# The plain attention stages of a two-block transformer kernel run the step of the rotary ones

**Profile.** How to read it: one execution, slowest core, us unless ns; L and a number is a source line. 1 busy time by engine, 2 the same in 40 slices (tenths; PEclk the granted TensorE clock), 3 DMA queues, 4 the chain that set the end, 5 groups by cost and what they waited for, 6 DMA issues and landing times.

```text
span 3533.9 us, 126943 instructions
## 1 busy us (share of the span) xinstructions
PE 3429.8 (97%) x43541; PEld 3080.9 (87%) x43541; DVE 2510.6 (71%) x7586; ACT 2772.6 (78%) x11217; POOL 1984.6 (56%) x1929
## 2 busy tenths in 40 slices
PE   7999999999999999998998999999999999999989
PEld 6888888888888888887987999999999999999989
DVE  5666666666666666666997888888888888888732
ACT  5777777777777777775556888888888888888867
POOL 2444444443333333333448888888888777777832
PEclk9999999999999999999999999999999999999999
DMA  6000000000000000000000000000000000000001
GB/s 150 1 0 0 0 0 0 0 1 26 1 0 0 0 0 0 0 0 22 0 4 4 1 0 0 0 0 0 1 3 2 0 0 0 0 0 0 2 15 34
DMA packets 32990, 23.48 MB, mean 7 GB/s; under 512 B 13088, under 2 KB 29408, under 8 KB 32864
## 3 DMA queue, kind: packets, MB, share of 16 engines
q1 hardware_dynamic: 32863, 21.81, 2.5%
HBM read 17.61 MB, written 4.19 MB: 6 GB/s over the span
## 4 chain that ended last, share of the span: by engine, by line
PE 87%; DVE 6%; issue 4%; ACT 1%; DVEq 1%; POOL 1%; SPq 0%; DMA 0%; ACTq 0%; POOLq 0%
PE bank L1115 14%; PE bank L1116 10%; PE bank L1117 10%; PE bank L1177 7%; PE bank L1292 7%; PE bank L1325 7%; PE bank L1186 7%; PE bank L1334 6%; PE bank L1150 6%; PE bank L1311 5%; PE bank L1163 3%; PE bank L1396 2%; PE bank L1388 2%; DVE kT L1060 1%; PE bank L1108 1%
## 5 line engine op out<-in xcount | busy, mean ns | idle before, releaser
L417 POOL TENSOR_TENSOR probs<-probs,inv_sum 128x1024 f32<-128x1024 f32 (+1 forms) x256 | 472.2, 1844 | 724.0 <-DVE inv_sum L886 724.0
L563 ACT ACTIVATE probs<-bank,neg_max 128x128 f32<-128x128 f32 (+1 forms) x2048 | 718.1, 381 | 24.3 <-DVE neg_max L879 18.6
L659 ACT ACTIVATE probs<-bank,neg_max 128x128 f32<-128x128 f32 (+1 forms) x2048 | 717.6, 384 | 2.3 <-DVE neg_max L984 2.3
L458 POOL TENSOR_TENSOR probs<-probs,inv_sum 128x1024 f32<-128x1024 f32 (+1 forms) x256 | 472.2, 1845 | 157.5 <-DVE inv_sum L992 157.5
L659 ACT ACTIVATION_READ_ACCUMULATOR probs<-bank,neg_max 128x1 f32 x2048 | 466.3, 228 | 0.0
L563 ACT ACTIVATION_READ_ACCUMULATOR probs<-bank,neg_max 128x1 f32 x2048 | 458.2, 224 | 0.0
L448 POOL TENSOR_TENSOR qT<-times_cos,times_sin 128x512 f32<-128x512 f32 x256 | 324.2, 1287 | 135.1 <-DVE times_sin L978 135.1
L977 DVE TENSOR_TENSOR times_cos<-bank,rot_cos 128x512 f32<-128x512 f32 (+1 forms) x512 | 345.6, 675 | 8.8 <-POOL qT L448 6.0
L978 DVE TENSOR_TENSOR times_sin<-bank,rot_sin 128x512 f32<-128x512 f32 (+1 forms) x512 | 345.0, 674 | 0.0
L984 DVE TENSOR_REDUCE neg_max<-bank 128x4 f32<-128x512 f32 (+1 forms) x512 | 340.4, 666 | 5.0 <-PE bank L1292 5.0
L1115 PE MATMUL bank<-h_hi,w_q_hi 128*128 128x256 f32 x1024 | 314.3, 307 | 29.1 <-DVE c_lo L838 14.1
(11 more groups left out here) (136 smaller groups left out, 9606.4 us busy)
## 6 DMA issues: line engine op xcount, KB each, us to landing
out<-x_all SPq DMA_DIRECT2D x64, 64.0 KB, 1.5
ctx_all<-in_ctx SPq DMA_DIRECT2D x1, 2880.0 KB, 35.2
times_cos<-in_L_xcond_q SPq DMA_DIRECT2D x2, 512.0 KB, 5.4
w_o<-in_L_xcond_o_w SPq DMA_DIRECT2D x2, 512.0 KB, 13.1
w<-in_L_xcond_ff_w SPq DMA_DIRECT2D x3, 256.0 KB, 3.1
x_all<-in_x SPq DMA_DIRECT2D x1, 512.0 KB, 4.0
times_sin<-in_L_xcond_k SPq DMA_DIRECT2D x1, 512.0 KB, 5.8
probsT_upper<-in_L_xcond_v SPq DMA_DIRECT2D x1, 512.0 KB, 6.7
```

The costliest lines, as they stand in the source:

```text
L417: pool.tensor_tensor(pg, pg, r, ALU.mult).then_inc(p_ready, 1)
L458: pool.tensor_tensor(pg, pg, r, ALU.mult).then_inc(rp_ready, 1)
L563: last = act.activation(probs[:, g, i, 0:nk], bank[g % 2][:, i * nk:(i + 1) * nk], ACT.Exp, bias=neg_max[:, par, h:h + 1], accum_out=row_s ...
L659: last = act.activation(probs[:, g, i, 0:nk], bank[g][:, i * nk:(i + 1) * nk], ACT.Exp, bias=neg_max[:, par, at:at + 1], accum_out=row_sum ...
```

**Starting point.**

- median of three runs: 3531.78 us
- profiled execution: 3535.68 us, its span 3533.9 us
- TensorE matmuls busy over the span: 97%
- VectorE, ScalarE, GpSimd busy: 71%, 78%, 56%
- chain that ended last: PE 87%, DVE 6%, issue 4%
- one copy of a PSUM bank on VectorE (L898): 0.69 us
- stage 0 and 1 (plain): from the start to about 1655 us
- stage 3 and 4 (rotary): from about 1855 us to the last MLP, which ends the span

**Computes.**

```python
def _attn(x, ctx, Wq, Wk, Wv, Wo, bo, heads):      # block 0, for x (64, 128, 128)
    q = (x @ Wq).reshape(b, n, heads, -1)
    k = (ctx @ Wk).reshape(b, j, heads, -1)
    v = (ctx @ Wv).reshape(b, j, heads, -1)
    sim = jnp.einsum('bihd,bjhd->bhij', q, k) * q.shape[-1] ** (-0.5)
    attn = jax.nn.softmax(sim, axis=-1)
    out = jnp.einsum('bhij,bjhd->bihd', attn, v).reshape(b, n, -1)
    return out @ Wo + bo
h = _ada_ln(x, t, n1_w, n1_b); x = _attn(h, h, q1, k1, v1, o1_w, o1_b, H) + x
h = _ada_ln(x, t, n2_w, n2_b); x = _attn(h, context, q2, k2, v2, o2_w, o2_b, H) + x
h = _ada_ln(x, t, n3_w, n3_b); x = _ff(h, ff_w1, ff_b1, ff_w2, ff_b2) + x
```

**Patch.** The functions for the plain stages go away on all engines, and one `attention` serves both kinds. TensorE has one step for both; ScalarE, VectorE and GpSimd have a `plain_step` and a `rotary_step`. The plain stages now use all eight PSUM banks as the rotary ones do: scores in banks 0 to 3, both transposes and both halves of the attended values in banks 6 and 7. `HEAD, TAIL` of the unrolled steps go from 2, 6 to 4, 8 in all stages, and the third raw weight gets its own place and time of loading.

```diff
-HEAD, TAIL = 2, 6
+HEAD, TAIL = 4, 8
 # TensorE, one step; before (plain stages)
-                    turned(0)
-                    qk(0, 1)
-                    if prev:
-                        attend(*prev, 1 - par, 0, ...)
-                    turned(1)
-                    qk(2)
-                    scores(st, b, slot, 1)
-                    qk(3)
-                    if prev:
-                        attend(*prev, 1 - par, 1, None)
-                    if nxt:
-                        project_v(*nxt, (slot + 1) % SLOTS, 0)
-                        project_v(*nxt, (slot + 1) % SLOTS, 1)
-                    if prev:
-                        project_out(*prev)
-                    if fed:
-                        turn(*fed, par, 6)
-                    if nxt:
-                        scores(*nxt, (slot + 1) % SLOTS, 0)
 # after (both kinds; the rotary stages had this order already)
+                        project_item(*pair, b, par, to, 0)
+                        project_item(*pair, b, par, to, 1)
...
+                        attend(*late, par, 1)
+                        attend(*late, par, 0)
...
+                        project_v(b, slot, 0, pair)
...
+                        turn(*fed, par, 7)
...
+                        project_v(b, slot, 1, pair)
...
+                        project_out(*late)
...
+                        project_item(*pair, b, par, to, 2)
+                        project_item(*pair, b, par, to, 3)
...
+                        turn_probs(*prev, 0, fed)
...
+                        scores(b, slot)
...
+                        turn_probs(*prev, 1, None)
 # scores: all heads of a sequence in one go
+                    for k in range(QT):
+                        for g in range(GROUPS if st["rot"] else 2):
+                            if st["rot"]:
+                                rows, to, at, first, done = slice(HR * g, HR * (g + 1)), g, k // 2, k % 2 == 0, k % 2 == 1
+                            else:
+                                rows, to, at, first, done = slice(DH * g, DH * (g + 1)), 2 * (k // HG) + g, k % HG, True, True
+                            last = pe.matmul(bank[to][:, at * nk:(at + 1) * nk], qT[rows, k, slot, :],
+                                             kT[rows, k, slot, 0:nk], start=first, stop=done)
 # ScalarE, plain stages: before, then after
-                    turned(0, 0)
-                    exps(st, b, par, 0)
-                    qk(0)
-                    exps(st, b, par, 1)
-                    qk(1)
-                    qk(2, 3)
-                    exps(st, b, par, 2)
-                    exps(st, b, par, 3)
-                        modulate(*fed, slot, 6)
-                        copy_v(*nxt, 1 - par, 0)
-                        copy_v(*nxt, 1 - par, 1)
+                        copy_item(pair[0], b, par, to, 1)
+                        modulate_in_place(*fed)
+                        exps(*prev, 1 - par, 2)
+                        exps(*prev, 1 - par, 3)
+                        copy_turned(*prev, 0, 0)
+                        normalize(*ahead, 1 - par)
+                        copy_item(pair[0], b, par, to, 3)
+                        copy_turned(*prev, 1, 1)
+                        exps(st, b, par, 0)
+                        exps(st, b, par, 1)
 # VectorE, plain stages, after
+                        copy_item(pair[0], b, par, to, 0)
+                        group_max(*prev, 1 - par, 2)
+                        copy_attended(*late, 1)
+                        copy_attended(*late, 0)
+                        copy_v(b, par, 0)
+                        sums_inverse(*prev, 1 - par, 0)
+                        group_max(*prev, 1 - par, 3)
+                        copy_v(b, par, 1)
+                        feed(fed, now, b, slot)
+                        add_product(*late, 6)
+                        sums_inverse(*prev, 1 - par, 1)
+                        result_statistics(*late, *entering)
+                        copy_turned(*prev, 0, 1)
+                        copy_item(pair[0], b, par, to, 2)
+                        group_max(st, b, par, 0)
+                        copy_turned(*prev, 1, 0)
+                        group_max(st, b, par, 1)
```

More of the change, by code:

```diff
@@ L257, in parts_at, with raw_source, bank_item, added @@
             return None
[L260 to L266, removed]
+        def raw_source(st, m):
+            return raw_w[m] if m != "v" else first_raw_v if st["s"] == 0 else raw_w["q"]
         def item(st, b, i):
+            return b * QK + ((st["kfirst"] + 2) * QK + i)
+        def bank_item(st, b, i):
+            return b * 2 + ((st["kfirst"] + 2) * 2 + i)
+        def added(st, b, i):
             return b * QK + ((st["rfirst"] + 2) * QK + i)
         def count(st, b, each, i):
[L274 to L279, removed]
+            return b * each + (st["kfirst"] * each + i)
+        def over_attention(eng, st, step):
             if not st["prev"]:
@@ L283, in over_rotary @@
                     step(b, b % SLOTS)
-            over(eng, step, 4, 8)
+            over(eng, step)
             if not st["next"]:
-                for b in range(NB, NB + 4):
+                for b in range(NB, NB + 4 if st["rot"] else NB + 2):
                     step(b, b % SLOTS)
@@ L295, in off, with over @@
             return other and (other, (b + k) % NB)
-        def over(eng, step, head=HEAD, tail=TAIL):
-            for b in range(head):
+        def over(eng, step):
+            for b in range(HEAD):
                 step(b, b % SLOTS)
-            with eng.Fori(0, (NB - head - tail) // SLOTS) as turn:
+            with eng.Fori(0, (NB - HEAD - TAIL) // SLOTS) as turn:
                 for k in range(SLOTS):
-                    step(turn * SLOTS + (head + k), (head + k) % SLOTS)
-            for b in range(NB - tail, NB):
+                    step(turn * SLOTS + (HEAD + k), (HEAD + k) % SLOTS)
+            for b in range(NB - TAIL, NB):
                 step(b, b % SLOTS)
@@ L396, in new_inv_std, with scale_probs @@
             def new_inv_std(st, b, between=None):
[L398 to L408, removed]
-                    inv_std("new", b + (st["first"] + 1), mean_var[:, bass.ds(b, 1), 1], at_b(rstd, b))
-            def normalize(st, b, par, p):
-                nk = st["nk"]
-                pool.wait_ge(inv_ready, b * PAIRS + (st["kfirst"] * PAIRS + p + 1))
+                if st["s"] in NORM_ON_SCALAR:
+                    ready_norm("new", b, b + (st["first"] + 1), b + (NORM_ON_SCALAR[st["s"]] * NB + 1), between)
+                    return
+                if st["s"] < STAGES - 1:
+                    inv_std("new", b + (st["first"] + 1), mean_var[:, bass.ds(b, 1), 1], at_b(rstd, b))
+                if between:
+                    between()
+            def scale_probs(pst, pb, par, p):
+                nk = pst["nk"]
+                pool.wait_ge(inv_ready, count(pst, pb, PAIRS, p + 1))
                 pg = probs[:, 2 * p:2 * p + 2, :, 0:nk].rearrange("p g h j -> p (g h) j")
@@ L420, in attention @@
                 if st["s"] == 0:
[L421 to L432, removed]
-                    if prev:
[L434 to L440, removed]
+                    for b in range(5):
+                        ready_norm("in", b, b + 1, b + 1)
                 pool.wait_ge(ld_w[st["s"]], DMA_INC * len(load_order[st["s"]]))
@@ L450, in add_parts, with plain_step, rotary_step @@
                                        ALU.add).then_inc(add_done, 1)
[L452 to L460, removed]
+                def plain_step(b, slot):
+                    par = slot % 2
+                    late, prev, now, ahead = off(st, b, -2), off(st, b, -1), off(st, b, 0), off(st, b, 6)
+                    if prev:
+                        scale_probs(*prev, 1 - par, 0)
+                        scale_probs(*prev, 1 - par, 1)
+                    if late:
+                        new_inv_std(*late)
+                    if ahead and ahead[0]["s"] == 0 and not (isinstance(b, int) and b < -1):
+                        ready_norm("in", ahead[1], ahead[1] + 1, ahead[1] + 1)
+                    if now:
+                        add_bias(st, b)
+                def rotary_step(b, slot):
                     par, to = slot % 2, (slot + 2 - slot % 2) % SLOTS
@@ L484, in step @@
                         add_parts(pair[0], b, par, to, 3)
-                over_rotary(pool, st, step)
+                over_attention(pool, st, rotary_step if st["rot"] else plain_step)
             def mlp(st):
@@ L505, in _ @@
             for st in stages:
-                mlp(st) if st["kind"] == "mlp" else rotary(st) if st["rot"] else attention(st)
+                attention(st) if st["kind"] == "attn" else mlp(st)
         @block.scalar
@@ new lines, in normalize @@
+            def normalize(nst, b, par):
+                first = nst["first"]
+                if nst["cross"] and isinstance(b, int) and b == 0:
+                    act.wait_ge(*((rstd_ready["ctx"], 2) if nst["cnorm"] else (ld_c, DMA_INC)))
```

(206 more changed lines are left out.)

556 lines of the change are left out of this document (166 added, 390 removed).

**Predicted.** The prediction took TensorE to bound the kernel. Shorter plain steps were to save 51 us in stage 0 and 72 us in the plain cross stage, 123 together, less about 8 given back: 115 net, 3417 us, range 3397 to 3452.

**After the run.** Faster: a run takes 3.2% less time than it did.

The kernel after takes 3418.13 us (median of four runs, 3417.55 to 3418.43), the kernel before, timed beside it, 3532.49 us. The ratio is 0.9675 with a 95% interval of 0.9658 to 0.9691: 114 us less.

The account below looks back on a forecast made before the run.

Parts of the forecast that it names:

- TensorE bounds the plain stages: Where the change acts, TensorE limits the time: busy 671 of 680 us in stage 0, at full clock.
- The gap is the order of TensorE's list: Plain steps take 12.50 and 12.82 us against the rotary 11.74 because they enter 64-row blocks three times per step, not once.
- The sign that the forecast read it from: First 128-row matmul behind a score block lasts 0.38 us, the following 0.28; it delays the next by 0.22 us.
- The new plain step takes 11.70 us: Stages 0 and 1: the plain step falls to 11.65 to 11.75 us, gaining 51 and 72 us, 123 together.
- About 8 us are given back at the ends: The longer pipeline fills at the start and drains before the MLP, costing about 8 us and leaving 115 us net.
- VectorE holds: VectorE's load per plain step rises from 8.2 to 10.2 of 11.7 us, so it should just hold.
- The strongest way to the other side: VectorE, waiting in order between copies, sets stage 0 and 1 steps at 12.8 us or more; about 3550 us; slower 0.04.

**Why the number came out, and which steps of the forecast did not.**

The forecast was 3417 us, and 3418.13 us was measured. It hits that closely by luck: two steps were off in opposite directions, the gain in the loops 18 us too small and what is given back at the ends of the stages 16 us too small.

**TensorE bounds the plain stages: right.** Before and after it is busy 97% of the span. The same 43541 matmuls are issued, the step in the loop of stage 0 fell from 12.39 to 11.43 us and that of stage 1 from 12.69 to 11.45 us, while the steps of the rotary stage 3 stayed within 0.02 us.

**The gap is the order of TensorE's list, with blocks of 64-row tiles entered once per step and not three times: right, and shown for one cut; this is the main cause.** Putting one item of the k projection (128-row tiles) into the block of 64-row tiles, with the same work on every engine, took the kernel after from 3418 to 3478 us. That is 0.50 us per plain step in the loop: 0.35 us for the cut with its two changes of tile shape and 0.15 of issue ahead of the block. The traces of before and after give the same price per change, 0.86 us for five changes fewer (nine before, four after). Over 128 steps 0.86 us are 110 us, out of the 141 us that the loops gained; the one cut put back 60 us, the issue included, and the rest of the 110 is read from the distances of the blocks, not from a run. The Trainium skill states in "TensorEngine Tiling (Array Packing)", Key Properties: "Changing tiling mode (not just tile) drains the TensorE". The trace agrees as far as each cut has a price, 0.17 us per change; that a drain is what takes the time, no run here shows.

**The sign that the forecast read it from: misread in part.** It took the 0.22 us by which the first 128-row matmul behind a score block delays the next as the mark of a change of shape. Behind the output projection, whose tiles have the same shape, that delay is 0.21 us, and inside a run 0.12. So the sign marks a new place in the list, with or without a change of shape.

**The new plain step takes 11.70 us, the rotary step's time less a little: mis-sized.** It took 11.43 and 11.45. The forecast priced the scores by the duration of the rotary block, 2.07 us, and took the rotary step less a tenth at most. The block of 32 records of 64-row tiles takes 1.84 us to the next start, where the rotary block of 64 records of 32-row tiles takes 2.13 (2303.04 to 2305.17 us) and two more changes of tile shape come with it. By that the step had to be 0.3 us shorter than the rotary one's 11.77. Whether the records or the changes make that difference is not shown. The steps before were a little short of the forecast's as well: 12.50 and 12.82 were counted from records at the edges of windows, where the distances of the sequences give 12.39 and 12.69. Together the sum was 64 x 0.96 + 64 x 1.24 = 141 us in the loops, not 123.

**About 8 us are given back at the ends: mis-sized, it was 24 us.** The rates of the loops alone would have the kernel after 59.9 us ahead at the 63rd sequence; it is 49.2 us ahead (its output projection starts at 782.5 us for 831.7), so 10.7 us are lost at the passage from stage 0 to 1. At the end of stage 1 it is 118.9 ahead where the rates, counted on from the last steps of the loop, give 130.5: 11.6 us lost, and 1.7 us more go later. The forecast put this down to the filling and draining of a longer pipeline. In fact most of it is a wait made by the change: VectorE stands 2.9 us in each of six steps waiting for ScalarE's part of the next weights, where at the end of stage 0 it stood 0.2 us before. With VectorE's part done one step later the time fell from 3418.1 to 3401.8 us, and the whole 10.7 us of stage 0 came back (771.8 us at the 63rd sequence, 59.9 ahead). About 8 of the 24 us remain, and no run here says what they are.

**VectorE holds: right in the loops, wrong at the ends of the stages.** It is busy 345.51/400 x 11.43 = 9.9 us per step of stage 0 (10.2 was expected), and from 300 to 700 us no wait of TensorE's matmuls is listed. The strongest way to the other side, VectorE's waits in order setting every step, came true in six steps of 128.

**The waits taken away: not priced by themselves.** Before, TensorE waited 0.36 us per step of stage 1, mostly for VectorE's c_lo (the lo part of the context), and 0.1 us per step of stage 0 for h_lo; over 64 steps each that is about 30 of the 141 us. The forecast had this only inside the steps that it counted, 12.50 and 12.82 us. It was read from the traces; no run put these waits back alone, and how much of them went with the new deal of copies and how much with the third sequence in flight is open.

**What to carry to other kernels.**

On a bound TensorE, count in its list per step how often the work and the shape of its tiles change, and price it from the distances between the starts of the blocks, not from the share of busy time, which hides it: here 0.17 us per change of shape, and 97% busy before and after. In this kernel it paid to put work of one tile shape together even though that took more PSUM banks and one more sequence in flight. Then look at the rare steps: an engine that has become nearly full has no room for a wait in order, and a job whose input another engine makes late belongs one step further on.

**What the runs showed of the hardware that was not expected.**

**A hole in TensorE's work costs more than its length.** In the second of the long steps at the end of stage 0, where TensorE stands behind VectorE's wait for the next weights, the trace shows a wait of 2.73 us, and the step is 15.75 - 11.43 = 4.32 us too long. The windows of the kernel after around it (length; busy of PE, PEld, DVE, ACT, POOL; clock; DMA):

```profile
723.10:727.70 4.60, 1.94 (x33) 1.69 (x32) 1.81 (x3) 3.24 (x14) 0.00 (x0) 1.00 0.01 4
727.70:730.30 2.60, 2.30 (x9) 1.61 (x10) 2.60 (x7) 0.87 (x4) 0.01 (x1) 0.85 0.00 0
730.30:733.30 3.00, 3.00 (x18) 3.00 (x16) 1.93 (x6) 2.38 (x14) 1.88 (x1) 0.56 0.00 0
733.30:737.20 3.90, 3.90 (x62) 3.77 (x62) 2.30 (x10) 1.60 (x4) 3.00 (x4) 1.00 0.01 2
```

After the hole the granted clock is 0.85 and then 0.56, so for the most part at the lower of its two levels, 1.2 GHz of 2.4, and back at 1.00 from 733.3 us on. The output projection in that stretch takes 2.99 us where it takes 1.70 at the full clock: 1.3 us of the 4.3 are lost there, and a second wait of 0.2 us stands in between. With the hole gone (VectorE's part of the weights one step later) the granted clock from 700 to 775 us is 1.00 where it was 0.93.

**A wait may cost time that no busy engine explains.** With the 64-row work cut in two by one item of k, 0.15 us ahead of the first transposes came in the looped steps (11.93 us) and not in the unrolled ones (11.78). The profile calls it issue; what it is wasn't looked into further.
